# Loading a small bias first, letting the first scores start before a bias is prepared, and sharing the final addition among three engines

## The edit

In the first stage the load of the key bias is issued directly after the key weights, ahead of the first context chunk and of x. In the attention, GpSimd spreads the queries of entry 0 before it makes the ones; TensorE waits for ones and value bias parts only in its first value product; VectorE prepares the bias parts after the softmax of the first pair. In the last stage the even tiles are loaded by SyncE's queue and the odd ones by ScalarE's; VectorE adds tiles 0, 2, 4, 5 and 6 as before; for tiles 1, 3 and 7 ScalarE multiplies by the shares and GpSimd adds, and ScalarE's queue stores them. Three semaphores of the routing become one with three counts.

```diff
@@ -119,9 +119,9 @@
         @block.sync
         def _(sp):
             sp.dma_start(a["wk"][:, :, :], d["wk"].rearrange("(c p) n -> p c n", p=P)).then_inc(a["wk_loaded"], 16)
+            sp.dma_start(a["bk"][:, :], d["bk"]).then_inc(a["wk_loaded"], 16)
             load_chunk(sp, d, a, 0, 0)
             sp.dma_start(sb["x"][:, :, :], d["x"].rearrange("(t p) d -> p t d", p=P)).then_inc(x_loaded, 16)
-            sp.dma_start(a["bk"][:, :], d["bk"]).then_inc(a["wk_loaded"], 16)
             for c in range(1, RAW):
                 load_chunk(sp, d, a, 0, c)
             sp.dma_start(a["wq"][:, :, :], d["wq"].rearrange("(c p) n -> p c n", p=P)).then_inc(a["q_loaded"], 16)
@@ -553,14 +553,14 @@
                     a["qT"][:, j, n * L:(n + 1) * L].unsqueeze(1).broadcast_to([P, HG, L]),
                     sb["gmask"][:, :].unsqueeze(2).broadcast_to([P, HG, L]), ALU.mult).then_inc(qbd_ready, 1)
 
+            for j in range(KD):
+                spread_part(0, j)
             c = Chain(pool, ones_ready)
             c.link(pool.iota(sb["unused"][:, :].bitcast(U32), pattern=[[0, 1]], base=2 * TOK, channel_multiplier=1,
                              allow_small_or_imprecise_dtypes=True))
             c.link(pool.memset(ones_row[:, :], 0.0))
             for r in range(0, 96, 32):
                 c.link(pool.memset(ones_row[r:r + 1, :], 1.0))
-            for j in range(KD):
-                spread_part(0, j)
             lower_chunk(pool, pool, a, 1, 0)
             for g in range(TILES):
                 n, t, rows = tile(g)
@@ -649,6 +649,9 @@
             def values(p):
                 if p:
                     pe.wait_ge(vn_ready, p)
+                else:
+                    pe.wait_ge(ones_ready, 5)
+                    pe.wait_ge(bv_chain, 9)
                 nc.tensor.matmul(ps_v[:, :, :].rearrange("p t n -> p (t n)"), ones_row[:, :],
                                  bvp[:, :].unsqueeze(1).broadcast_to([96, 2, D]), start=True, stop=False,
                                  skip_group_check=True)
@@ -674,8 +677,6 @@
                                            start=(t == 0 and c == 0), stop=(t == NT - 1), skip_group_check=True)
                 ins.then_inc(pv_done, 1)
 
-            pe.wait_ge(ones_ready, 5)
-            pe.wait_ge(bv_chain, 9)
             m = 0
             for i in range(PAIRS + 3):
                 if i < PAIRS:
@@ -752,8 +753,6 @@
 
                 return [tile(g)[0] for g in outputs_of(i - 1) if tile(g)[1] == NT - 1]
 
-            dve.wait_ge(a["loaded"], 16 * A_LOADS)
-            value_bias_parts()
             for i in range(PAIRS + 4):
                 if i < PAIRS:
                     softmax_part(2 * i)
@@ -761,6 +760,9 @@
                     take_output(n)
                 if i < PAIRS:
                     softmax_part(2 * i + 1)
+                if i == 0:
+                    dve.wait_ge(a["loaded"], 16 * A_LOADS)
+                    value_bias_parts()
                 if 1 <= i <= PAIRS:
                     scale_values(i - 1)
@@ -1718,7 +1721,7 @@
         gates_done, values_done, gelu_done = sem("e_gates_done"), sem("e_values_done"), sem("e_gelu_done")
         hid_done, hid_turned, hidT_ready = sem("e_hid_done"), sem("e_hid_turned"), sem("e_hidT_ready")
         down_done, y_taken, out_ready = sem("e_down_done"), sem("e_y_taken"), sem("e_out_ready")
-        stored = sem("e_stored")
+        stored, pool_added, back_scaled = sem("e_stored"), sem("e_pool_added"), sem("e_back_scaled")
         block = ctx.enter_context(nc.Block())
@@ -1763,6 +1766,22 @@
                 return None
             return T + 1, (turn if b < BUFS - 1 else turn + 1), (b + 1) % BUFS
 
+
+        VECTOR_TILES, POOL_TILES = (0, 2, 4, 5, 6), (1, 3, 7)
+
+        def load_back(eng, t):
+
+            eng.dma_start(back[:, t, :, :], d["routed"][0:2 * TOK, :].rearrange("(i t p) d -> t p i d", i=2, p=P)[t])\
+               .then_inc(y_back[t // 2], 16)
+
+        def store_out(eng, t):
+
+            if t in POOL_TILES:
+                eng.wait_ge(pool_added, 2 * POOL_TILES.index(t) + 2)
+            else:
+                eng.wait_ge(out_ready, VECTOR_TILES.index(t) + 1)
+            eng.dma_start(d["out"][t * P:(t + 1) * P, :], sb["x"][:, t, :]).then_inc(stored, 16)
+
         def columns(w, half):
 
             return w[:, :].rearrange("p (c n) -> p c n", n=HR)[:, :, half * HR // 2:(half + 1) * HR // 2]
@@ -1800,12 +1819,10 @@
             all_tiles(sp, one, routed_only=True)
             for b in range(BUFS):
                 sp.wait_ge(put[b], 16 * RTILES // BUFS)
-            for t in range(TT):
-                sp.dma_start(back[:, t, :, :], d["routed"][0:2 * TOK, :].rearrange("(i t p) d -> t p i d", i=2, p=P)[t])\
-                    .then_inc(y_back[t // 2], 16)
-            for t in range(TT):
-                sp.wait_ge(out_ready, t + 1)
-                sp.dma_start(d["out"][t * P:(t + 1) * P, :], sb["x"][:, t, :]).then_inc(stored, 16)
+            for t in range(0, TT, 2):
+                load_back(sp, t)
+            for t in VECTOR_TILES:
+                store_out(sp, t)
             sp.wait_ge(stored, 16 * TT)
 
         @block.gpsimd
@@ -1847,6 +1864,12 @@
                     put_rows(i - BUFS)
             for i in range(RTILES - BUFS, RTILES):
                 put_rows(i)
+            for n, t in enumerate(POOL_TILES):
+                pool.wait_ge(back_scaled, n + 1)
+                pool.tensor_tensor(sb["x"][:, t, :], sb["x"][:, t, :], back[:, t, 0, :], ALU.add).then_inc(pool_added, 1)
+                pool.wait_ge(pool_added, 2 * n + 1)
+                pool.tensor_tensor(sb["x"][:, t, :], sb["x"][:, t, :], back[:, t, 1, :], ALU.add)\
+                    .then_inc(pool_added, 1)
 
         @block.tensor
         def _(pe):
@@ -1990,12 +2013,23 @@
                     if after and half == 0:
                         take_x_high(*after)
                 if kind == "shared" and T == 1:
-                    act.wait_ge(mine_ready, 1)
+                    act.wait_ge(places_made, MINE_MADE)
                     nc.scalar.copy(sel[:, :, :], mine[:, :].unsqueeze(2).broadcast_to([96, RTILES, P]))\
                         .then_inc(sel_ready, 1)
 
             def tail():
                 take_turned("routed", TT + RTILES - 1, RTILES // BUFS - 1, BUFS - 1, 1)
+                for b in range(BUFS):
+                    act.wait_ge(put[b], 16 * RTILES // BUFS)
+                for t in range(1, TT, 2):
+                    load_back(act, t)
+                for t in POOL_TILES:
+                    act.wait_ge(y_back[t // 2], 32)
+                    for i in range(2):
+                        ins = nc.scalar.activation(back[:, t, i, :], back[:, t, i, :], ACT.Copy, scale=share[:, t, i:i + 1])
+                    ins.then_inc(back_scaled, 1)
+                for t in POOL_TILES:
+                    store_out(act, t)
 
             act.wait_ge(diff_ready, 1)
             nc.scalar.activation(ex[:, :], diff[:, :], ACT.Exp).then_inc(ex_ready, 1)
```

More of the change, by code:

```diff
@@ L1704, in experts @@
         diff_ready, ex_ready = sem("e_diff_ready"), sem("e_ex_ready")
-        taken_ready, rank_ready, mine_ready = sem("e_taken_ready"), sem("e_rank_ready"), sem("e_mine_ready")
-        owner_ready, slot_ready, sel_ready = sem("e_owner_ready"), sem("e_slot_ready"), sem("e_sel_ready")
+        taken_ready, rank_ready = sem("e_taken_ready"), sem("e_rank_ready")
+        places_made, sel_ready = sem("e_places_made"), sem("e_sel_ready")
+        SLOTS_MADE, OWNERS_MADE, MINE_MADE = 1, 2, 3
         scattered = sem("e_scattered")
@@ L1828, in _ @@
             pool.wait_ge(f["slots_cleared"], 16)
-            pool.wait_ge(slot_ready, 1)
+            pool.wait_ge(places_made, SLOTS_MADE)
             for t in range(TT):
@@ L1835, in _ @@
                                             rows[:, t, i, :], None).then_inc(scattered, 16)
-            pool.wait_ge(owner_ready, 1)
+            pool.wait_ge(places_made, OWNERS_MADE)
             for i in range(RTILES):
@@ L2051, in assign_owners @@
                                                ALU.mult, ALU.add))
-                nc.vector.tensor_copy(weight_row[:, :], weight_row_f[:, :]).then_inc(owner_ready, 1)
+                nc.vector.tensor_copy(weight_row[:, :], weight_row_f[:, :]).then_inc(places_made, 1)
                 nc.vector.tensor_scalar(mine[:, :], owner[0:96, :], f["part_row"][:, 0:1], None, ALU.is_equal)\
-                    .then_inc(mine_ready, 1)
+                    .then_inc(places_made, 1)
             def assign_rows():
@@ L2066, in assign_rows @@
                                                placed[:, :, :, :].rearrange("p t i e -> p (t i) e"), AX_X, ALU.add))
-                nc.vector.tensor_copy(slot[:, :], slot_f[:, :, :].rearrange("p t i -> p (t i)")).then_inc(slot_ready, 1)
+                nc.vector.tensor_copy(slot[:, :], slot_f[:, :, :].rearrange("p t i -> p (t i)")).then_inc(places_made, 1)
             def multiply(kind, T, turn, b, half):
```

## What the kernel has to compute

```python
x = x + _L0_xattn_ref(_layernorm(x), ctx_1024, ctx_1024, Wq, bq, Wk, bk, Wv, bv, Wo, bo)
x = x + _L0_attn_ref(_layernorm(x), ...)
x = x + _L0_ffn_ref(_layernorm(x), ...)

def _L0_xattn_ref(queries, keys, values, ...):
    q = (queries @ Wq + bq).reshape(N, L, H, D)
    k = (keys @ Wk + bk).reshape(N, S, H, D)
    v = (values @ Wv + bv).reshape(N, S, H, D)
    sm = jnp.einsum('nlhd,nshd->nlhs', q, k) / math.sqrt(D)
    sm = jax.nn.softmax(sm, axis=1)
    attn = jnp.einsum('nlhs,nshd->nlhd', sm, v).reshape(N, L, H * D)
    return attn @ Wo + bo

def _L0_ffn_ref(x, ...):
    ...
    top_val, top_idx = jax.lax.top_k(logits, 2)
    top_w = jax.nn.softmax(top_val, axis=-1)
    ...
    yr = jnp.einsum('end,ne->nd', yE, w)
    return (ys + yr).reshape(B, T, Dm)
```

## The kernel as it stood

| what | before |
| --- | --- |
| median of 3 runs | 1546.05 us (1544.67 to 1546.56) |
| profiled execution, its time | 1546.07 us |
| profiled execution, its span | 1544.3 us |
| mean granted TensorE clock | 0.983 |
| busy share PE, VectorE, ScalarE, GpSimd | 88%, 85%, 68%, 72% |
| TensorE idle before the first scores of the attention | 4.85 us |
| ScalarE idle before its first split | 8.24 us |
| VectorE, reading back and adding | 1533.49 to 1542.15 us of the span |

### Its profile

One profiled execution on the slowest core, in us unless ns is written; L12 is line 12 of the kernel. 1 busy time (PEld: TensorE's weight loads), 2 busy tenths in 40 slices (PEclk: granted clock), 3 DMA queues, 4 the chain that ended last, 5 costly groups with the idle time before them and its releaser, 6 DMA issues. The chain is left out here.

```text
span 1544.3 us, 33967 instructions
## 1 busy us (share of the span) xinstructions
PE 1356.6 (88%) x12662; PEld 1018.4 (66%) x12662; DVE 1310.7 (85%) x1703; ACT 1048.4 (68%) x2455; POOL 1107.2 (72%) x1096
## 2 busy tenths in 40 slices
PE   4999999999999999978777777777777899999995
PEld 4788888888888888866333333333333678888884
DVE  4999999999999999997679999999999644666664
ACT  4666666666666666643689999999999334556552
POOL 1888888888888888763379999999999452444431
PEclk9999999999999999999899999999999999999998
DMA  4215131111111111003756020120000016899884
GB/s 124 60 44 130 44 83 49 38 45 44 37 44 37 45 37 45 1 2 67 196 105 88 3 45 1 11 38 1 1 1 2 1 52 251 302 307 312 305 311 133
DMA packets 106862, 132.93 MB, mean 86 GB/s; under 512 B 43274, under 2 KB 97617, under 8 KB 103256
## 3 DMA queue, kind: packets, MB, share of 16 engines
q1 hardware_dynamic: 96872, 61.58, 17.0%
q0 software_dynamic: 9840, 69.35, 12.7%
HBM read 110.45 MB, written 14.47 MB: 81 GB/s over the span
## 5 line engine op out<-in xcount | busy, mean ns | idle before, releaser
L570 POOL TENSOR_TENSOR half<-prob 128x512 f32<-128x512 f32 (+1 forms) x208 | 266.7, 1282 | 104.2 <-ACT prob L606 102.6
L602 ACT ACTIVATE prob<-ps_s,mx 128x64 f32<-128x64 f32 (+1 forms) x624 | 151.5, 322 | 236.3 <-DVE prob L715 236.3
L1380 DVE TENSOR_TENSOR state<-ps_u,state 128x1024 f32<-128x1024 f32 x252 | 297.4, 1220 | 7.2 <-POOL state L1243 3.1
L710 DVE TENSOR_REDUCE mx<-ps_s 128x16 f32<-128x1024 f32 (+1 forms) x208 | 253.3, 1218 | 8.8 <-PE ps_s L643 5.0
L1338 PE MATMUL ps_y<-state,cz 128*32 128x256 f32 x2048 | 247.8, 384 | 1.8 <-DVE zs L1360 1.0
L643 PE MATMUL ps_s<-qbd,kT 64*128 64x256 f32 (+1 forms) x1664 | 215.9, 394 | 18.0 <-ACT prob L602 12.4
L715 DVE TENSOR_TENSOR prob<-ps_s,mx 128x832 f32<-128x832 f32 (+1 forms) x208 | 213.1, 1024 | 7.1
L643 PEld LDWEIGHTS ps_s<-qbd,kT 64*128 64x128 f32 (+1 forms) x1664 | 149.9, 183 | 62.4 <-issue 29.8
L606 ACT ACTIVATE prob<-prob 128x832 f32<-128x832 f32 (+1 forms) x208 | 190.7, 917 | 0.0
L1338 PEld LDWEIGHTS ps_y<-state,cz 128*32 128x32 f32 x2048 | 109.1, 110 | 106.3 <-issue 30.0
L1320 PE MATMUL ps_u<-x_rows,b_diag 48*128 48x256 bf16 x1024 | 79.0, 274 | 109.6 <-DVE state L1380 105.0
(11 more groups left out here) (267 smaller groups left out, 3398.1 us busy)
## 6 DMA issues: line engine op xcount, KB each, us to landing
raw<-in_ctxT_dram SPq DMA_DIRECT2D x80, 268.0 KB, 2.8
x_rows<-ssm_x SPq DMA_DIRECT2D x96, 64.0 KB
raw<-in_ctxT_dram SPq DMA_DIRECT2D x16, 261.0 KB, 2.8
b_diag<-blank SPq DMA_DIRECT2D x2, 2048.0 KB, 9.0
slot_rows<-blank SPq DMA_DIRECT2D x1, 3469.5 KB, 18.2
xg<-slot_rows SPq DMA_DIRECT2D x27, 128.0 KB, 5.1
ssm_x<-xp SPq DMA_DIRECT2D x6, 384.0 KB, 3.8
back<-y_slots SPq DMA_DIRECT2D x8, 256.0 KB, 4.8
```

The lines of the kernel that those rows point to most:

```text
L570: pool.tensor_tensor(half[0:rows, :, :], prob[0:rows, g % SLOTS, :, 0:L // 2], prob[0:rows, g % SLOTS, :, L // 2:L], ALU.add).then_inc(hal ...
L602: ins = nc.scalar.activation(prob[0:rows, g % SLOTS, h, :], part[:, h, :], ACT.Exp, bias=mx[0:rows, g % 2, h:h + 1])
L710: nc.vector.tensor_reduce(mx[0:rows, g % 2, :], part, AX_X, ALU.max, negate=True)\
L1380: nc.vector.tensor_tensor(h, flat(ps_u[k % 2][:, :, :]), h, ALU.add).then_inc(state_ready, 1)
```

## Timing with the edit

The edit hardly moved the run time (+0.41%).

The kernel became slower: 1552.16 us, median of 9 runs (1549.37 to 1555.72), against 1545.99 us for the kernel before, 10 runs (1543.76 to 1548.16). The ratio is 1.0041, with a 95% interval of 1.0030 to 1.0052, so between 4.6 and 8.0 us were lost. The profiled execution of after took 1550.69 us with a span of 1549.0 us, against 1546.07 and 1544.3 us: 4.7 us more.

What follows compares the result with a forecast made beforehand. Savings outside the loops counted once each, with x's landing bounding the start, VectorE the attention and transfers the final read-back: 1.9 + 0.5 + 0.6 = 3.0 us, from 1546.05 to 1543.0 us, range 1541.2 to 1545.4.

Steps and rivals of the forecast that it cites:

- The step that failed: Last stage: after tile 7 only two ScalarE scalings and two GpSimd additions follow, ending near 1541.6; gain 0.6 us.
- the sum: Whole kernel: 1.9 + 0.5 + 0.6 = 3.0 us gained, from 1546.05 to 1543.0 us.
- GpSimd against VectorE at the end: Last stage, part of the slower case: GpSimd's additions run 0.5 us longer against VectorE.
- The attention: Attention stage: scores need only GpSimd's spread, VectorE bounds the stage and reaches the second pair sooner; gain 0.5 us.
- The count: Attention: VectorE's 4 us of bias parts move behind the first two tiles; second pair at about 43.5 instead of 44.12.
- The early scores: Attention: first scores no longer wait for value bias parts (4.85 us of idle TensorE), only for GpSimd's spread, about 34 us.
- The start: First stage: x lands at 10.3 us, its statistics wait for x alone instead of beginning at 12.20; gain 1.9 us.
- The rival in the prediction: Attention and end: TensorE at half clock, bias parts 4 us pure addition, GpSimd's additions 0.5 us longer; 1548.6 us, slower 0.03.

## Review

### Why the prediction was wrong

The forecast was 1543.0 us, 3.0 us faster, from three gains: 1.9 us in the first stage, 0.5 us in the attention and 0.6 us at the end. The kernel took 1552.16 us against 1545.99, 6.2 us slower.

**Main cause: GpSimd's closing drain at the end.** At the end of the last block all engines drain and meet. In this block, whose GpSimd issued indirect DMAs, GpSimd's drain (its wait until its own work is finished) ended 8.0 us after its last working instruction, in all eight kernels traced. Before the change that instruction ended at 1528.46 us of the span, so the drain was over at 1536.46 and cost nothing beside VectorE's additions and the stores, after which SyncE closed at 1544.05. With three of the eight tiles given to GpSimd, its last addition ended at 1540.72 and its drain at 1548.73, while SyncE was ready at 1543.02: 5.7 us in which nothing computed and nothing was transferred. Three kernels show that this is the cause. A single clearing of 0.10 us on GpSimd behind the last addition, added to the kernel before, gave 1553.03 us against 1545.87. The last stage of the change alone gave 1551.19 against 1545.87. The whole change with VectorE adding all tiles, two loading queues kept, gave 1546.51, a ratio of 0.9999 (0.9989 to 1.0009), and the wait at the closing was back at 0.2 us.

**The step that failed** was the one that said the end comes 0.6 us earlier because the last additions end near 1541.6 instead of 1542.15. They ended even earlier, at 1541.0, and SyncE reached the closing 0.8 us sooner, counted from the last routed store (15.79 us against 16.55). Even that gain isn't shown to come from the change: a kernel with the old sixteen additions and one queue took 15.78 us there. And the sum took the last store for the end of the kernel, and left out what the engine that was given work must do after it. GpSimd looked free for the last 16 us of the kernel before; with its drain it had 7.6 us to spare (1536.46 to 1544.05), and its new work ended 12.3 us later than its old.

**GpSimd against VectorE at the end**, which the prediction named as a risk of 0.5 us, did come, but not on the path that set the end: VectorE's operations of 0.485 us took up to 0.94 us and GpSimd's additions 0.72 to 1.01 us where they overlapped, and VectorE's last addition still ended at 1541.0 us, against 1542.15 before.

**The attention lost where 0.5 us of gain was forecast.** By my count VectorE would reach the second pair at 43.5 us on the old scale instead of 44.12. Counted from the start of the stage it got there after 14.16 us instead of 11.69. The count took 4 us for the bias parts behind the first pair; they took 7.17 us. In front of the first pair they took 3.93 us: the first four ran beside GpSimd's clearings, at 0.28 to 0.42 us each, two beside its spreading of the queries, at 0.66 and 0.72, and three after it, at 0.28 and 0.42 again. Behind the first pair they ran beside GpSimd's additions. These rows of after show them, VectorE's and GpSimd's in order of time:

```profile
35.45 1.23 POOL L287 TENSOR_TENSOR ctxl<-raw,ctxh 128x536 fp32r<-128x536 f32 x1 [3.95 <-ACT ctxh L279]
...
36.03 2.17 DVE L700 CAST bvp<-bv 32x256 bf16<-32x256 f32 x2
...
36.78 1.28 POOL L570 TENSOR_TENSOR half<-prob 128x512 f32<-128x512 f32 x1
...
38.83 1.41 POOL L287 TENSOR_TENSOR ctxl<-raw,ctxh 128x536 fp32r<-128x536 f32 x1
...
39.18 1.20 DVE L704 CAST bvp<-bv_left 32x256 bf16<-32x256 f32 x1
...
40.42 0.28 DVE L700 CAST bvp<-bv 32x256 bf16<-32x256 f32 x1
...
41.77 1.28 POOL L570 TENSOR_TENSOR half<-prob 128x512 f32<-128x512 f32 x1 [1.53 <-ACT prob L606]
...
41.96 1.24 DVE L704 CAST bvp<-bv_left 32x256 bf16<-32x256 f32 x1
```

The same cast takes 0.28 us while GpSimd is idle (at 40.42) and 1.20 or 1.24 us when it starts during a GpSimd addition; it ends 0.14 or 0.15 us after that addition. The Trainium skill, "SBUF — State Buffer", section "Who interferes with whom", says that VectorE and GpSimd share a pair of ports, that casts, and beside a GpSimd instruction that reads SBUF also operations with two inputs in SBUF, can need it, and that whoever comes second waits for the whole instruction of the other. The trace agrees for both kinds: casts of 0.28 us took 1.2, and a subtraction of 0.42 us took 0.91 at 38.24. The maximum, which reads PSUM, kept its 1.22 us.

The cost of this move was measured: with the new order of the attention alone the kernel took 1548.77 us against 1545.87, ratio 1.0022 (1.0013 to 1.0032). In the traces the attention lasted 672.51 to 675.32 us in the three kernels with the bias parts behind the first pair, and 670.50 to 671.71 us in the five with them in front, one of which also had the early scores. The granted clock doesn't explain it: with the attention alone changed TensorE had the half clock for 3.4 us of that stage, against 10.2 us before, and the stage was still 2.8 us longer (673.58 us against 670.74).

The early scores gained nothing that can be seen, and this is the second thing that the count left out: TensorE makes key products of the next batch entry ahead of the second pair's scores, and these wait for GpSimd's low part of a chunk whose load begins only with the stage. In after:

```profile
36.73 0.59 PE L297 MATMUL ps_k<-ctxh,wkh 128*128 128x268 f32 x1 [3.74 <-POOL ctxl L287]
...
39.71 3.12 PE L643 MATMUL ps_s<-qbd,kT 64*128 64x256 f32 x16
```

That is 10.63 us after the stage began, against 10.51 before the change, although the first scores began 2.8 us sooner (1.38 against 4.19). With the bias parts in front again and the scores still early, VectorE waited 3.48 us for the second pair's scores and started it after 12.14 us. So even unstretched bias parts wouldn't have brought the second pair before 11.69 us. By these rows an estimate is that some 2.0 of the 2.5 us (14.16 less 12.14) are the bias parts behind the first pair, and some 0.5 us the later scores; no run took away GpSimd's additions alone.

**The start was right in its mechanism.** A gain of 1.9 us was forecast from x landing at 10.3 us and the statistics no longer waiting behind the key bias. With the key bias moved alone the kernel took 1543.36 us against 1545.25, 1.9 us less (ratio 0.9986, 0.9973 to 0.9998). That this is the forecast to a tenth is luck, since the interval reaches from 0.3 to 4.2 us; in that trace the stage was 2.1 us shorter, with x landing at 9.9 us. In the trace of the whole change the stage was even 3.4 us shorter, because x landed at 8.8 us, 6.5 us after its issue instead of 8.3.

**The sum.** By the medians the parts alone give -1.9, +2.9 and +5.3 us, together +6.3; the whole change gave +6.2. With intervals of 1.4 to 2.2 us to either side of each part, so close an agreement is luck as well; what it shows is that no part of several us is missing. The state space output stage, 28.90 us before and 30.98 us after, isn't part of it: its code is the same. Over the eight kernels it lasted 28.90 to 31.04 us, in just the order in which TensorE's clock was granted at half (1.2 GHz) within it: for 1.7 us in the shortest and 6.3 us in the longest. Before the clock fell TensorE was doing small transposes and products with pauses of up to 1.65 us. Kernels whose code is the same up to there differ by over a us. Such swings are why differences of 2 us between single traces prove little here.

**The rival in the prediction**, 1548.6 us by a clock at half and bias parts as pure addition, came near the size of the attention's loss (2.9 us measured alone), but by another cause. The clock was at half from 31.8 to 42.0 us, after TensorE had idled 2.04 us ahead of the first scores, and before the change from 35.6 to 42.4. By the trace TensorE had the scores of the second pair's first tile 12.7 us after the stage began, and VectorE, with its bias parts stretched to 7.17 us, came to them only after 14.16. It missed the 5.7 us at the end, and so the range of 1541.2 to 1545.4 us missed the time.

### What to carry to other kernels

Before you give work to an engine that looks idle near the end, look at when it closes: the kernel ends when the last engine has drained, and not with the last store. Here GpSimd's last instruction had to end 8 us before SyncE's closing; beyond that, each us later was a us lost. So moving three of eight tiles, which brought SyncE to its closing at most 0.8 us sooner, cost 5.3 us. And small VectorE operations that are moved to fill a gap should be priced by what GpSimd does at that moment: nine of them took 3.9 us beside clearings and the spreading of the queries, and 7.2 us beside additions. And an engine that starts sooner gains nothing if what it needs next still comes at its old time, as the second pair's scores did here.

### What the runs showed of the hardware that I had not expected

- GpSimd's drain at the end of the last block ended 7.99 to 8.01 us after its last working instruction, whatever that was: an indirect DMA (five kernels), an addition (two) or a clearing of one word per partition (one). In after the last indirect DMA had ended 12.5 us before that addition did, so the 8 us aren't counted from it. In the other blocks of before and after in which GpSimd worked, none of them with indirect DMAs from it, the drain ended 0.05 to 0.24 us after its last instruction. That the indirect DMAs are what makes it long fits this, but no run took them away, so it stays open.
- The profile's waits named TensorE's sequencer for the 5.9 us of closing, and its busy shares and windows showed empty time. Only the records of the drains told which engine was late.
- The state space output stage, the same code in eight kernels, took 28.90 us with 1.7 us of it at the half clock, 29.61 with 3.3, 30.07 with 4.3 and 31.04 with 6.3, the granted clock read from the traces.
- The 1 MB load of x landed 8.0 to 8.6 us after its issue in the four kernels with the key bias behind it in the queue, and 6.3 to 7.6 us after it in the four with the key bias ahead. I had expected the order to move the small load only. Why the large one lands sooner wasn't looked into; part of it is that it is issued 0.48 us later.
